# Two sets of matrix transposes of a transformer block moved from TensorE to DMA

### What is the reference?

```python
def attn(x, Wq, Wk, Wv, Wo):          # B=2, S=4096, D=4096, 32 heads of 128, one shared K/V head
    Q = (x @ Wq.T) by heads; K = x @ Wk.T; V = x @ Wv.T
    rotate Q and K (rope)
    for i in range(0, S, 256):        # windows of 512 keys, half overlapping
        a = sigmoid(Qw Kw^T * scale);  a = a / sum(a)
        wout = a @ Vw
        out[i:i+256] = (1 - alpha) * out[i:i+256] + alpha * wout[:256]   # alpha from 0 to 1
        out[i+256:i+512] = wout[256:]
    return out @ Wo.T

def ffn(x, base_W, router_W, lora_A, lora_B):      # 8 experts of rank 16, top 2
    w = top-2 gates of softmax(x @ router_W.T), made to sum to 1
    mid = (x @ lora_A) * w
    return x @ base_W.T + 2 * (mid @ lora_B)

x = x + layernorm(attn(layernorm(x)))
x = x + layernorm(ffn(layernorm(x)))
```

### What was edited?

The four transposes of a step on TensorE and ScalarE's copy into `attn_T` become two DMA transposes of 128x256 from SyncE's queue, straight from `bl` to `attn_T`; `bl` is written anew when those of two steps before have landed. The transposes of the second norm and their copies become one DMA transpose of 128x4096 for each tile, from `y` to `ln2T`, issued from the same queue behind the next tile's residual load and store; the router waits for it. The PSUM bank that the attention transposes used is free, so a third group of the output projection is laid into the last four steps of attention (`GAPS_END` goes from a sum of 15 to 22), and the order of banks changes.

```diff
--- before.py
+++ after.py
@@ -38,14 +38,14 @@
 
 GAPS = [5, 5, 3, 5, 4, 2, 3, 3]
 LAST_FILL = -(-(len(UNITS) - 2 * NQF) * 32 // sum(GAPS))
-GAPS_END = [3, 3, 2, 2, 1, 1, 2, 1]
+GAPS_END = [4, 4, 2, 3, 2, 2, 3, 2]
 
 D_EARLY = 30
 
 NFULL = 6
 ZC = 3328
 
-BK = [6, 7, 0, 1, 2, 3, 4, 5]
+BK = [6, 7, 5, 0, 1, 2, 3, 4]
 
 
 def _rope_cache(S=4096, Dh=DH, base=10000.0):
@@ -223,8 +223,7 @@
     s_sig = sem("s_sig")
     s_av = sem("s_av")
     s_bl = sem("s_bl")
-    s_at = sem("s_at")
-    s_ate = sem("s_ate")
+    s_tr = [sem("s_tr0"), sem("s_tr1")]
 
     s_pmm = sem("s_pmm")
     s_pev = sem("s_pev")
@@ -236,8 +235,7 @@
     s_sq = sem("s_sq")
     s_r2 = sem("s_r2")
     s_ap2 = sem("s_ap2")
-    s_t2 = sem("s_t2")
-    s_t2e = sem("s_t2e")
+    s_t2d = [sem("s_t2d0"), sem("s_t2d1")]
     s_rt = sem("s_rt")
     s_dl = sem("s_dl")
     s_ex = sem("s_ex")
@@ -299,11 +297,25 @@
         for k in range(3, NTX):
             x_tile(k)
 
+        for i in range(NSTEP):
+            hp, c = i // 4, i % 4
+            e.wait_ge(s_bl, 4 * (i + 1))
+            for h in range(2):
+                e.dma_start_transpose(
+                    out=attn_T[:, 2 * hp + h, 256 * c:256 * c + 256].rearrange("p (a b) -> p a b", a=2),
+                    in_=bl[i & 1][:, h, :, :].rearrange("p a b -> p (a b)")).then_inc(s_tr[i & 1], 16)
+
         def residual(t):
             e.dma_start(out=xre[t & 1][:, :], in_=xb_dram[t * 128:(t + 1) * 128, :]).then_inc(s_xre[t & 1], 16)
 
+        def ln2_transpose(t):
+            e.wait_ge(s_ap2, t + 1)
+            e.dma_start_transpose(out=ln2T[:, :, t * 128:(t + 1) * 128], in_=y[:, t, :]
+                                  ).then_inc(s_t2d[t & 1], 16)
+
         e.wait_ge(s_xb, 16 * NT)
-        e.wait_ge(s_at, NSTEP)
+        for p in range(2):
+            e.wait_ge(s_tr[p], 16 * NSTEP)
         residual(0)
         residual(1)
         for t in range(NT):
@@ -311,6 +323,9 @@
             if t + 2 < NT:
                 residual(t + 2)
             e.dma_start(out=x1_dram[t * 128:(t + 1) * 128, :], in_=y[:, t, :]).then_inc(s_x1w[t & 1], 16)
+            if t >= 1:
+                ln2_transpose(t - 1)
+        ln2_transpose(NT - 1)
         for t in range(2):
             if t == 0:
                 e.wait_ge(s_x1w[0], 64)
@@ -489,16 +505,6 @@
                                  skip_group_check=True)
             m.then_inc(s_av)
 
-        def at_transposes(i):
-            e.wait_ge(s_bl, 4 * (i + 1))
-            if i >= 1:
-                e.wait_ge(s_ate, i)
-            for h in range(2):
-                for qh in range(2):
-                    n = 2 * h + qh
-                    m = e.transpose(psb[5][:, n * 128:(n + 1) * 128], bl[i & 1][:, h, qh, :], identB[:, :])
-            m.then_inc(s_at)
-
         def o_mm(s, t, d):
 
             p = 4 * s + d // 8
@@ -515,18 +521,19 @@
 
         def o_early(t, d0=0, d1=D_EARLY):
 
-            if t < 2 and d0 == 0:
+            if t < 3 and d0 == 0:
                 e.wait_ge(s_qf, len(UNITS))
             for d in range(d0, d1):
                 if d == 0 or d == 28:
-                    e.wait_ge(s_ate, 56 if d == 0 else 60)
+                    for p in range(2):
+                        e.wait_ge(s_tr[p], 16 * (56 if d == 0 else 60))
                 o_mm(0, t, d)
                 yield
 
-        def o_first_two():
+        def o_first_three():
             for d0, d1 in ((0, 16), (16, D_EARLY)):
-                yield from o_early(0, d0, d1)
-                yield from o_early(1, d0, d1)
+                for t in range(3):
+                    yield from o_early(t, d0, d1)
 
         for j in range(6):
             if j == 0:
@@ -539,7 +546,7 @@
             gaps = GAPS if i < LAST_FILL else GAPS_END
             if i == LAST_FILL:
                 fill(rest, 64)
-                rest = o_first_two()
+                rest = o_first_three()
             if more:
                 scores(i + 1, 0)
             fill(rest, gaps[0])
@@ -554,8 +561,6 @@
             if more:
                 scores(i + 1, 3)
             fill(rest, gaps[4])
-            if i >= 1:
-                at_transposes(i - 1)
             fill(rest, gaps[5])
             if more:
                 scores(i + 1, 4)
@@ -564,13 +569,12 @@
             fill(rest, gaps[7])
             if more:
                 scores(i + 1, 5)
-        fill(rest, 2 * D_EARLY)
-
-
-        fill(o_early(2), D_EARLY)
-        at_transposes(NSTEP - 1)
+        fill(rest, 3 * D_EARLY + 1)
+
+
         fill(o_early(3), D_EARLY)
-        e.wait_ge(s_ate, NSTEP)
+        for p in range(2):
+            e.wait_ge(s_tr[p], 16 * NSTEP)
         for t in range(4):
             for d in range(D_EARLY, 32):
                 o_mm(0, t, d)
@@ -584,22 +588,14 @@
                         o_mm(s, t, d)
 
 
-        def t2_fill(r, f):
-            i = 4 * r + f
-            if f == 0:
-                e.wait_ge(s_ap2, r + 1)
-            e.wait_ge(s_pev, 56 + (i & 1) + 1) if i < 2 else e.wait_ge(s_t2e, i - 1)
-            for j in range(8):
-                d = 8 * f + j
-                m = e.transpose(psb[6 + (i & 1)][:, j * 128:(j + 1) * 128], y[:, r, d * 128:(d + 1) * 128],
-                                identB[:, :])
-            m.then_inc(s_t2)
+        def ln2_landed(t):
+            e.wait_ge(s_t2d[t & 1], 16 * (t // 2 + 1))
 
         def router(r):
-            e.wait_ge(s_t2e, 4 * (r + 1))
+            ln2_landed(r)
             if r == 0:
                 e.wait_ge(s_ra, 16)
-            e.wait_ge(s_pev, 56 + 3 + r) if r < 2 else e.wait_ge(s_mg, r - 1)
+            e.wait_ge(s_pev, 56 + 4 + r) if r < 2 else e.wait_ge(s_mg, r - 1)
             for d in range(32):
                 m = e.matmul(ps[r & 1][:, 0:136], ln2T[:, d, r * 128:(r + 1) * 128], ra_s[:, d, :],
                              start=(d == 0), stop=(d == 31))
@@ -607,11 +603,11 @@
 
         def mid_transpose(r):
             e.wait_ge(s_mg, r + 1)
-            e.wait_ge(s_pev, 56 + 5) if r == 0 else e.wait_ge(s_mte, r)
+            e.wait_ge(s_pev, 56 + 6) if r == 0 else e.wait_ge(s_mte, r)
             e.transpose(psb[2][:, 0:128], midg[r & 1][:, :], identB[:, :]).then_inc(s_mt)
 
         def b_bank(s, t):
-            return ps[3 + t % 3] if s == 0 else ps[BK[t]]
+            return ps[(5, 3, 4)[t % 3]] if s == 0 else ps[BK[t]]
 
         def b_mm(s, t, d):
 
@@ -620,7 +616,7 @@
                 e.wait_ge(s_w[p % 6], w_piece(p))
             if d == 0:
                 if s == 0:
-                    e.wait_ge(s_pev, 56 + 6 + t) if t < 3 else e.wait_ge(s_yev, t - 2)
+                    e.wait_ge(s_pev, 56 + (3, 7, 8)[t]) if t < 3 else e.wait_ge(s_yev, t - 2)
                 elif s == 1:
                     e.wait_ge(s_yev, 8)
                 else:
@@ -648,8 +644,6 @@
                         o_mm(NSLAB - 1, g, d)
                     else:
                         b_mm(0, g - NT, d)
-                if 0 <= g - 4 < NT:
-                    t2_fill(g - 4, k)
                 if k == 1 and 0 <= g - 5 < NT:
                     router(g - 5)
             if g >= NT:
@@ -794,7 +788,7 @@
                 step(e.scalar_tensor_tensor(at2[qh][:, :], ps[3 + qh][:, 129:257], u12[w][:, qh:qh + 1],
                                             at1[qh][:, :], ALU.mult, ALU.add))
             if h == 0 and i >= 2:
-                e.wait_ge(s_at, i - 1)
+                e.wait_ge(s_tr[i & 1], 32 * (i // 2))
             for qh in range(2):
                 e.wait_ge(s_ch, ch - 1 + qh)
                 e.scalar_tensor_tensor(bl[i & 1][:, h, qh, :], ps[3 + qh][:, 258:386], u4[w][:, qh, 1:2],
@@ -959,26 +953,12 @@
             e.activation(out=sig[i & 1][:, j, :], in_=ps[n % 3], func=AF.Sigmoid, scale=SCALE,
                          bias=kbias_s[:, c * 6 + j:c * 6 + j + 1]).then_inc(s_sig)
 
-        def at_evict(i):
-            hp, c = i // 4, i % 4
-            e.wait_ge(s_at, i + 1)
-            e.activation(out=attn_T[:, 2 * hp:2 * hp + 2, 256 * c:256 * c + 256],
-                         in_=psb[5][:, 0:512].rearrange("p (h q) -> p h q", h=2),
-                         func=AF.Copy).then_inc(s_ate)
-
         e.wait_ge(s_cst, 32)
         for j in range(6):
             sigmoid(0, j)
-        for i in range(NSTEP):
-            if i + 1 < NSTEP:
-                for j in range(4):
-                    sigmoid(i + 1, j)
-            if i >= 1:
-                at_evict(i - 1)
-            if i + 1 < NSTEP:
-                for j in range(4, 6):
-                    sigmoid(i + 1, j)
-        at_evict(NSTEP - 1)
+        for i in range(NSTEP - 1):
+            for j in range(6):
+                sigmoid(i + 1, j)
 
         e.activation(out=lnv[0][:, :], in_=eps_s[:, :], func=AF.Ln)
 
@@ -1006,13 +986,6 @@
             e.wait_ge(s_lnl, nln)
             e.activation(out=rstd[i][:, :], in_=lnv[i][:, :], func=AF.Exp, scale=-0.5).then_inc(s_r2)
 
-        def t2_evict(r, f):
-            i = 4 * r + f
-            e.wait_ge(s_t2, i + 1)
```

(12 more changed lines are left out.)

### What does the profiler show before the change?

The page is one execution under the profiler, slowest core; times in us unless marked ns, Lnnn a source line. Parts: engine busy times, 40 slices in busy tenths (PEclk is TensorE's granted clock), DMA queues, the critical chain, the costliest instruction groups (busy, mean ns, idle before and its releaser), DMA issues.

```text
span 1727.6 us, 27476 instructions; the slowest of 8 cores (1720.6 to 1727.6 us)
## 1 busy us (share of the span) xinstructions
PE 1642.7 (95%) x10320; PEld 880.1 (51%) x10320; DVE 734.2 (42%) x1879; ACT 565.8 (33%) x828; POOL 61.5 (4%) x120
## 2 busy tenths in 40 slices
PE   3699999999999999989999999999899999999996
PEld 2576455555555555544444444444564444444764
DVE  3687577677677767762011100117620100111155
ACT  3555444444444444451011100116640100110155
POOL 0000000000000000000000000000000000000000
PEclk9899999999999999999999999999999999999998
DMA  9957343544444422226844444446926444443468
GB/s 247 248 189 164 45 75 64 83 75 67 75 81 67 81 50 50 50 50 130 146 74 73 76 80 80 82 73 202 204 84 119 83 74 76 77 76 74 77 223 312
DMA packets 28448, 183.80 MB, mean 106 GB/s; under 512 B 3616, under 2 KB 4640, under 8 KB 9248
## 3 DMA queue, kind: packets, MB, share of 16 engines
q0 software_dynamic: 15936, 113.35, 38.7%
q1 hardware_dynamic: 12384, 68.71, 11.8%
HBM read 270.23 MB, written 33.55 MB: 176 GB/s over the span
## 4 chain that ended last, share of the span: by engine, by line
PE 88%; DMA 5%; DVE 4%; issue 1%; ACT 1%; DVEq 0%; SPq 0%; ACTq 0%; POOLq 0%
PE ps_all L407 25%; PE ps_all L509 23%; PE ps_all L628 19%; PE ps_all L487 5%; PE ps_all L471 5%; DMA xst<-x_ext 3%; PE ps_all L690 3%; DMA wp<-base_p 2%; PE ps_all L673 2%; PE ps_all L699 2%; PE ps_all L441 1%; PE ps_all L442 1%; PE ps_all L428 1%; DVE y L853 1%; PE ps_all L499 1%
## 5 line engine op out<-in xcount | busy, mean ns | idle before, releaser
L407 PE MATMUL ps_all<-ln1T,wq 128*128 128x512 bf16 x2048 | 522.4, 379 | 1.4 <-DVE rt L739 1.4
L509 PE MATMUL ps_all<-wp,attn_T 128*128 128x512 bf16 x2048 | 450.1, 380 | 1.0 <-DVE rt L739 1.0
L959 ACT ACTIVATE sig<-ps_all,kbias_s 128x512 bf16<-128x512 f32 x384 | 256.0, 686 | 277.5 <-PE ps_all L471 274.5
L628 PE MATMUL ps_all<-wp,ln2T 128*128 128x512 bf16 x1536 | 342.5, 380 | 4.2 <-DMA wp<-base_p 3.4
L509 PEld LDWEIGHTS ps_all<-wp,attn_T 128*128 128x128 bf16 x2048 | 199.5, 98 | 237.4 <-issue 2.0
L407 PEld LDWEIGHTS ps_all<-ln1T,wq 128*128 128x128 bf16 x2048 | 193.0, 98 | 201.4 <-issue 4.4
L628 PEld LDWEIGHTS ps_all<-wp,ln2T 128*128 128x128 bf16 x1536 | 149.6, 98 | 182.5 <-issue 5.9
L880 DVE BATCH_NORM_STATS2 bnz<-zt 128x6 f32<-128x512 bf16 (+1 forms) x56 | 36.3, 655 | 298.5 <-ACT zt L1028 298.5
L988 ACT ACTIVATE y<-ps_all 128x512 bf16<-128x512 f32 x64 | 37.9, 597 | 343.4 <-PE ps_all L509 343.4
L813 DVE BATCH_NORM_STATS2 bny_a<-y 128x6 f32<-128x512 bf16 x32 | 21.9, 692 | 291.8 <-ACT y L988 291.7
L471 PE MATMUL ps_all<-q,kT 128*128 128x512 bf16 x384 | 135.5, 380 | 4.1 <-ACT sig L959 2.4
(11 more groups left out here) (104 smaller groups left out, 1198.2 us busy)
## 6 DMA issues: line engine op xcount, KB each, us to landing
wq<-wq_p POOLq DMA_DIRECT2D x32, 1024.0 KB, 10.6
wp<-wo_p POOLq DMA_DIRECT2D x32, 1024.0 KB, 9.5
wp<-base_p POOLq DMA_DIRECT2D x32, 1024.0 KB, 8.4
xst<-x_ext SPq DMA_DIRECT2D x24, 1024.0 KB, 12.6
out<-ost SPq DMA_DIRECT2D x32, 512.0 KB, 3.0
xb_scratch<-x_ext POOLq DMA_DIRECT2D x8, 1024.0 KB, 18.7
xre<-xb_scratch SPq DMA_DIRECT2D x8, 1024.0 KB, 6.8
x_scratch<-y SPq DMA_DIRECT2D x8, 1024.0 KB, 10.3
```

Source lines behind the costliest of these rows:

```text
L407: m = e.matmul(bank[:, :], wq_s[h % 4][:, d, :], ln1T[:, d, 512 * f:512 * (f + 1)], start=(d == 0), stop=(d == 31))
L509: m = e.matmul(ps[BK[t]][:, :], attn_T[:, d, t * 128:(t + 1) * 128], wp_s[p % 6][:, d % 8, :], start=(d == 0), stop=(d == 31))
L628: m = e.matmul(b_bank(s, t)[:, :], ln2T[:, d, t * 128:(t + 1) * 128], wp_s[p % 6][:, d % 8, :], start=(d == 0), stop=False)
L959: e.activation(out=sig[i & 1][:, j, :], in_=ps[n % 3], func=AF.Sigmoid, scale=SCALE, bias=kbias_s[:, c * 6 + j:c * 6 + j + 1]).then_inc(s_sig)
```

### What were the times without the change?

| | before |
|---|---|
| time, median (us) | 1730.68 |
| profiled execution: time, span of the slowest core (us) | 1729.31, 1727.6 |
| TensorE matmul busy | 1642.7 us (95%) |
| VectorE, ScalarE busy | 734.2 us (42%), 565.8 us (33%) |
| DMA moved, mean rate | 183.80 MB, 106 GB/s |
| chain that ended last, by engine | TensorE 88%, DMA 5%, VectorE 4%, ScalarE 1% |
| transposes of `bl`, line 499 | 256 matmuls, 24.7 us busy |
| transposes of the second norm, line 594 | 256 matmuls, 20.4 us busy |

### Faster or slower?

Change in run time: +2.8%.

| | before | after |
|---|---|---|
| time, median (us) | 1730.66 | 1780.53 |
| ratio to before, 95% interval | | 1.0276 [1.0231, 1.0320] |
| profiled execution: time, span of the slowest core (us) | 1729.31, 1727.6 | 1777.8, 1776.2 |
| TensorE matmul busy (us) | 1642.7 | 1625.4 |
| last slab of the output projection begins (chain, us) | 1162.58 | 1201.35 |

The kernel became 2.8% slower, about 48 us. The medians are of all executions, one of which was in the chip's slower state for either kernel; the ratio leaves these out. TensorE is busy 17 us less, as meant, and yet ends later. The last row says where: at the last slab of the output projection 38.8 us of the 48.6 us between the two spans are already lost, so most of the loss lies in attention, and about 10 us in the second norm.

A forecast was written before the change was run, and what follows sets the result against it. TensorE was taken to bound the kernel at both changed places. Attention's gain of 16 us (14 + 4 - 2) and the second norm's net loss of 6 us gave 1731 - 16 + 6 = 1721 us, 8 in 10 between 1695 and 1772.

The forecast's parts named there:

- filled idle time in the last four steps: Attention's last four of 64 steps: the third output group's about 30 more matmuls, 6.5 us, fill some 4 us idle.
- paid 2 us at the end: Behind attention's last step: one early group, about 7 us of matmuls, hides the last blend and its DMA; 2 us lost.
- The strongest way to the other side: Second norm: 1 MB transposes take about 20 us instead of 5, routers wait some 75 us more; about 1775 us.
- The time with all transposes hidden: Whole kernel: if the transposes hide wholly, all 31 us come out; about 1698 us, still just within 2%.

### Why was the prediction wrong?

**The main cause.** In attention, DMA transposes that were in flight together with other bulk DMA came later than their buffers allow. Seven of the copies of x (DRAM to DRAM, 1 MB written, 19 us each, issued right behind a 1 MB weight load) ran beside them; the late transpose beside each took 12.7 to 28.3 us, where the median of all 128 is 3.7 us. The two `bl` buffers give about 12 us. VectorE stood for a free buffer, TensorE for VectorE (40.9 us of waits for the blend, 5.3 us before). With attention's transposes alone on DMA the kernel took 1762.85 us; with nothing changed but the copies moved into the output projection it took 1714.49 us. The whole change with the copies moved runs at 0.9969 of the kernel before, where the change as made ran at 1.0276.

**The step that failed: a term that was left out.** The prediction weighed DMA traffic only at the second norm, where the DMA engines were 91% busy. For attention it took transposes off TensorE (14 us), filled idle time in the last four steps (4 us), paid 2 us at the end, and put the lateness of the other 126 at nothing, without a reason. Attention's mean DMA share of about 40% hid bursts with copies in them (0.98 over the 13 us of the first, in the kernel after), and the copies were plain in the page before: eight issues, 18.7 us to landing, against the 12 us that the buffers give. Setting that slack against the longest other transfer would have raised the question.

**What the term measured.** 48 us: 1762.85 - 1714.49. The two profiled executions lie 51.7 us apart (spans of 1764.8 and 1713.1 us). Between them TensorE's waits for the blend fell by 31.7 us (35.7 to 4.0) and those for the rotation of Q by 8.4 us (10.5 to 2.1). The other 11.6 us fit the clock: with the copies in attention, the granted clock in the 7 us behind each of the five waits of more than 4 us was 0.69, 0.68, 0.80, 0.57 and 0.64, which by estimate (7 us times the missing share of the clock, added up) is 11.3 us of work at full clock that was not done; and twelve matmuls with V behind such a wait took 1.46 us instead of 0.86 us. That share was not isolated by a run.

**The gain in attention came out as put, once the copies were gone.** It was put at 16 us: 14 us of transposes, and 2 us net of idle time filled at the end. With attention's transposes on DMA and the copies moved, the time fell by 1730.55 - 1714.49 = 16.1 us. In the whole change with the copies moved, TensorE's idle time in the last 35 us of attention was 3.1 us, against 5.1 us before, which agrees with the 2 us. The kernel before with only the copies moved was not run. With the copies still in attention TensorE's waits there were 11.9 us in the kernel before, against 11.3 us with transposes on DMA and copies moved, so little of the gain should come from moving the copies as such; that is argued, not shown.

**The second norm was nearly right in size, in part by luck.** It was put at a loss of 6 us: 14.4 us of transposes removed, 20 us of stalls of routers and weight pieces. Done alone it cost 8.3 us. The stalls by the trace: the waits for the transposed tile (11.8 us), the gated product (11.4 us) and the weight pieces (6.2 us), 29.4 us in this run, against 10.4 us in the same three places before, so 19 us more. The gated product the prediction did not name. What is missing to 8.3 us fits a lower clock (0.81 from 1200 to 1250 us, 0.95 before), which no run isolated. The reason was partly right: the rate hangs on what else is in flight. With four weight pieces cut to a sixteenth the longest transpose fell from 35.5 to 13.7 us, and the part turned from a loss of 0.5% into a gain of 0.4%, some of it the lighter loads' own.

**The strongest way to the other side was put in the wrong stage.** It was 1 MB transposes of 20 us each that hold the routers; its 1775 us was near the time measured by luck, for another reason. One of the eight did take 36 us, but the norm's part stayed at 8 us. The time with all transposes hidden, 1698 us, should by its own terms read 1700 us (1731 - 31).

**What the pages say.** The Trainium skill, "DMA: Bandwidth & Descriptors", section "Issuing engines are not separate DMA queues", says that DMAs started by ScalarE, SyncE or GpSimd run on the same 16 DMA engines and interleave. The trace agrees: stores and loads put on ScalarE's queue slowed the transposes on SyncE's from about 10 to as much as 58 us. The Trainium skill, "Advanced Engine Details and Errata", section "X-Bar Transpose (TRN2)", calls transposing DMAs as fast as regular ones and expects 350 to 400 GB/s. The trace differs: in the kernel after, the 1 MB transposes took 6.8 us at best and 38.1 us at worst from issue to landing, about 154 and 28 GB/s; and with the second norm alone on DMA, 8 us in which nothing but the last two was in flight moved 1.69 MB, 211 GB/s. The measurement decides.

**Open.** How the DMA engines share time between queues, and so why transposes lose so much to other traffic, was not isolated; nor was a third `bl` buffer tried, which would lengthen the slack instead of shortening the delay. In the second norm the wait of 11 to 17 us for the gated product stayed in every run that kept the stores in SyncE's queue behind transposes. Stores and loads were moved to ScalarE's queue on the thought that residual loads standing behind the transposes cause it; the trace with the second norm alone on DMA points to the stores instead. VectorE has no wait for a residual load there, but 41.6 us of waits for stores (4.2 us before), which must land before it normalises a tile in place, and the gating of the router's product comes behind these in its order. No run moved the stores alone.

### What carries over to other kernels?

When work moves from an engine to DMA, compare the slack of its buffers with its latency at the worst moment, beside the longest bulk transfers that can be in flight, and not with its median or the stage's mean DMA share. Look for transfers that are free to go elsewhere: here moving eight copies, seven of which ran beside transposes, to a later stage was worth 53 us and turned a loss of 2.8% into a small gain. Do not give a transpose's neighbours a queue of their own on the assumption that this helps; here, in one line, a 1 MB transpose took about 10 us unless weight pieces loaded beside it, and with a second queue 37 to 58 us.

### What did the runs show of the hardware that was not expected?

In these runs a transposing DMA suffered far more from other traffic than a plain one. In the second norm with stores and loads on ScalarE's queue, the stretch of one transpose (DMA packets, MB, share of 16 engines by queue: q1 is SyncE's, q10 ScalarE's, q0 GpSimd's):

```profile
q1 hardware_dynamic: 2726, 0.69, 77.3%
q0 software_dynamic: 263, 1.91, 37.6%
q10 hardware_dynamic: 152, 1.11, 4.7%
```

In these 58 us SyncE's packets of 256 bytes took 77.3% of 16 x 58 us for 2726 of them, 263 ns each; in a quiet stretch of attention (1152 packets, 7.1% of 16 x 18 us) they took 18 ns. GpSimd's packets, of 7.3 KB, took 1.33 us each here (37.6% for 263) and 0.64 us in attention (288 packets, 58.0% of 16 x 20 us): twice as long, where the transposes' packets took fifteen times as long. Whether the small packets are the reason was not tested. All queues together moved 64 GB/s, while the engines counted as fully busy. And the transpose holds the queue that issues it: SyncE was held 1.2 us for a 64 KB transpose by the median, about 10 us for 1 MB, and 58 us here, against 0.4 us for the store of 1 MB.
